# Self attention with unnormalised exponentials, their sums multiplied into the attention product

### What does this kernel compute?

```python
x_norm = _ln(x, norm1_w) * (1 + sc_msa) + sh_msa
# q, k, v = x_norm @ qkv_W; q and k rotated (rope), 16 heads of 32
def _attn(q, k, v, mask):
    s = jnp.einsum('bqhd,bkhd->bhqk', q, k) * scale
    s = jnp.where(mask, s, jnp.finfo(s.dtype).min)
    a = jax.nn.softmax(s, axis=-1)
    return jnp.einsum('bhqk,bkhd->bqhd', a, v)
x = x + g_msa * (_attn(q, k, v, attn_mask).reshape(b, s, d) @ attn_out_W)
```

### What does the change do?

The exponentials go to the transposes as they are. VectorE takes one reciprocal for each slot, of 8 sums, each spread over 32 columns; TensorE turns these two 128x128 tiles into the free half of the attention bank ahead of the products; VectorE copies them to SBUF and multiplies the attention product by them as it takes it out of PSUM, in place of ScalarE's copy. GpSimd's pass over the exponentials is gone. The rounding of the next norm to its high part moves from ScalarE to GpSimd, at the same steps. The semaphore counts follow.

```diff
--- before.py
+++ after.py
@@ -1162,7 +1162,8 @@
         sin_done, roped = count("sin_done", 8), count("roped", 8)
         qk_high, qk_low = count("qk_high", 8), count("qk_low", 8)
         stack_in = [count(f"stack_in{w}", 12 * NG, 16) for w in range(2)]
-        scored, masked, exped, inverted, probs_done = (count(x, 2 * HS) for x in ("scored", "masked", "exped", "inverted", "probs_done"))
+        scored, masked, exped = (count(x, 2 * HS) for x in ("scored", "masked", "exped"))
+        inverted, inv_out = (count(x, 2 * NG) for x in ("inverted", "inv_out"))
         turned, turned_out = count("turned", 2 * HS), count("turned_out", 2 * HS)
         attended, att_out = count("attended", 2 * NG), count("att_out", 2 * NG)
         projected, gated_done, added = count("projected", TT), count("gated_done", TT), count("added", TT)
@@ -1178,7 +1179,8 @@
         vals = [sb(f"vals{n}", [P, TT, D]) for n in range(2)]
         mask_add = sb("mask_add", [P, TT, S], BF16)
         scores = sb("scores", [P, 2, S])
-        low_score, sums, inv = sb("low_score", [P, PR]), sb("sums", [P, PR]), sb("inv", [P, PR])
+        low_score, sums = sb("low_score", [P, PR]), sb("sums", [P, 2, HG, 2])
+        inv, inv_rows = sb("inv", [P, 2, HG, HD]), sb("inv_rows", [P, S // 2])
         probs = sb("probs", [P, PR, S])
         probs_t = sb("probs_t", [P, HG, KC, S // 2])
         att = sb("att", [P, NG, S])
@@ -1343,7 +1345,7 @@
         @block.gpsimd
         def _(pool):
             pool.wait_ge(k.cleared, 1)
-            for q in (sin_done, roped, probs_done, added):
+            for q in (sin_done, roped, added):
                 pool.sem_inc(q.sem, q.credit)
             pool.wait_ge(rope_in, 16)
             sin = rope[:, 1, :].unsqueeze(1).broadcast_to([P, 2, S // 2])
@@ -1368,12 +1370,6 @@
                 pool.wait_ge(cos_done.sem, cos_done.at(b, i + 1))
                 pool.tensor_tensor(with_cos[:, w, :], with_cos[:, w, :], swapped[:, w, :], ALU.add).then_inc(roped.sem, 1)
 
-            def tail(b, s):
-                for n in (2 * s, 2 * s + 1):
-                    tile = probs[:, n % PR, :]
-                    wait_apart(pool, inverted.sem, inverted.at(b, n + 1))
-                    pool.tensor_scalar(tile, tile, inv[:, n % PR:n % PR + 1], 0.0, ALU.mult, ALU.add).then_inc(probs_done.sem, 1)
-
             def project_out(b, t):
                 if t == 0:
                     pool.wait_ge(res_in.sem, res_in.at(b, 1))
@@ -1382,12 +1378,18 @@
                 pool.wait_ge(added.sem, added.at(b, t + 1))
                 pool.dma_start(row(dst, b)[:, t, :], res[:, t, :]).then_inc(stored.sem, 16)
 
-            schedule(pool, nothing, nothing, 1, nothing, tail, nothing, nothing, nothing, dense_out, norm_in, norm, nothing, nothing, nothing, nothing, nothing, project_out, nothing)
+            def norm_high(b, ch):
+                if ch == 0:
+                    wait_apart(pool, dense_mm.sem, dense_mm.at(b, 0))
+                wait_apart(pool, norm_full.sem, norm_full.at(b, ch + 1))
+                pool.tensor_copy(by_tile(xh[:, ch, :]), in_place(bf, ch)).then_inc(nm.high.sem, 1)
+
+            schedule(pool, nothing, nothing, 1, nothing, nothing, nothing, nothing, nothing, dense_out, norm_in, norm, nothing, norm_high, nothing, nothing, nothing, project_out, nothing)
 
         @block.scalar
         def _(act):
             act.wait_ge(k.cleared, 1)
-            for q in (norm_full, value_out, exped, turned_out, att_out):
+            for q in (norm_full, value_out, exped, turned_out):
                 act.sem_inc(q.sem, q.credit + (KC if q is norm_full else 0))
 
             def norm_out(b, ch):
@@ -1397,12 +1399,6 @@
                 act.activation(in_place(bf, ch), by_tile(dense[ch % 2][:, :]), ACT.Identity, bias=bf["mod"][:, 1, ch, :],
                                scale=bf["mod"][:, 0, ch, :]).then_inc(norm_full.sem, 1)
 
-            def norm_high(b, ch):
-                if ch == 0:
-                    act.wait_ge(dense_mm.sem, dense_mm.at(b, 0))
-                act.wait_ge(norm_full.sem, norm_full.at(b, ch + 1))
-                act.copy(by_tile(xh[:, ch, :]), in_place(bf, ch)).then_inc(nm.high.sem, 1)
-
             def dense_out(b, kind, t, par):
                 if kind == "value":
                     u = DENSE.index((kind, t))
@@ -1410,12 +1406,14 @@
                     act.copy(vals[par][:, t, :], dense[u % 2][:, :]).then_inc(value_out.sem, 1)
 
             def head(b, s):
+                slot, r = s // HG, s % HG
                 act.wait_ge(turned.sem, turned.at(b, 2 * s - PR + 2))
+                if r == 0:
+                    act.wait_ge(inverted.sem, inverted.at(b, slot - 1))
                 for n in (2 * s, 2 * s + 1):
                     act.wait_ge(masked.sem, masked.at(b, n + 1))
-                    act.wait_ge(inverted.sem, inverted.at(b, n + 1 - PR))
                     act.activation(probs[:, n % PR, :], scores[:, n % 2, :], ACT.Exp, bias=low_score[:, n % PR:n % PR + 1], scale=-1.0,
-                                   accum_out=sums[:, n % PR:n % PR + 1]).then_inc(exped.sem, 1)
+                                   accum_out=sums[:, slot % 2, r, n % 2:n % 2 + 1]).then_inc(exped.sem, 1)
 
             def tail(b, s):
                 slot, r = s // HG, s % HG
@@ -1425,12 +1423,6 @@
                     act.wait_ge(turned.sem, turned.at(b, 2 * s + i + 1))
                     act.copy(probs_t[:, r, 2 * i:2 * i + 2, :], turn_ps[i][:, :].rearrange("p (c n) -> p c n", c=2)).then_inc(turned_out.sem, 1)
 
-            def attended_out(b, slot, par):
-
-                act.wait_ge(attended.sem, attended.at(b, slot + 1))
-                half = slot % 2 * (S // 2)
-                act.copy(att[:, slot // 2, half:half + S // 2], att_ps[:, 0:S // 2]).then_inc(att_out.sem, 1)
-
             def weights():
                 act.wait_ge(c.projected.sem, c.projected.at(B - 1, TT))
                 wt.high(act, 2 * KC, 3 * KC)
@@ -1443,13 +1435,13 @@
                         part = with_cos[rows, 1, :] if low else high_part[rows, 1, :].bitcast(F32)
                         act.dma_start(stacks[1][HD * n:HD * n + HD, r, :].bitcast(F32), part).then_inc(stack_in[1].sem, 16)
 
-            schedule(act, weights, nothing, LAG, head, tail, nothing, attended_out, nothing, dense_out, nothing, nothing, norm_out, norm_high, nothing, nothing, nothing, nothing, first_stack)
+            schedule(act, weights, nothing, LAG, head, tail, nothing, nothing, nothing, dense_out, nothing, nothing, norm_out, nothing, nothing, nothing, nothing, nothing, first_stack)
 
         @block.vector
         def _(dve):
             dve.wait_ge(k.cleared, 1)
             for q in (cos_done, shuffled, qk_high, qk_low,
-                      masked, inverted, gated_done):
+                      masked, inverted, inv_out, gated_done, att_out):
                 dve.sem_inc(q.sem, q.credit)
 
             dve.wait_ge(c.dense_out.sem, c.dense_out.at(B, KC))
@@ -1513,10 +1505,20 @@
                                              ALU.add, ALU.min, low_score[:, n % PR:n % PR + 1]).then_inc(masked.sem, 1)
 
             def tail(b, s):
-                for n in (2 * s, 2 * s + 1):
-                    dve.wait_ge(exped.sem, exped.at(b, n + 1))
-                    dve.wait_ge(probs_done.sem, probs_done.at(b, n + 1 - PR))
-                    dve.reciprocal(inv[:, n % PR:n % PR + 1], sums[:, n % PR:n % PR + 1]).then_inc(inverted.sem, 1)
+                slot, r = s // HG, s % HG
+                if r == HG - 1:
+                    dve.wait_ge(exped.sem, exped.at(b, 2 * s + 2))
+                    dve.wait_ge(attended.sem, attended.at(b, slot))
+                    dve.reciprocal(inv[:, :, :, :], sums[:, slot % 2, :, :].rearrange("p r j -> p j r").unsqueeze(3).broadcast_to([P, 2, HG, HD])
+                                   ).then_inc(inverted.sem, 1)
+
+            def attended_out(b, slot, par):
+
+                half = slot % 2 * (S // 2)
+                dve.wait_ge(attended.sem, attended.at(b, slot + 1))
+                dve.tensor_copy(inv_rows[:, :], att_ps[:, S // 2:S]).then_inc(inv_out.sem, 1)
+                dve.wait_ge(inv_out.sem, inv_out.at(b, slot + 1))
+                dve.tensor_tensor(att[:, slot // 2, half:half + S // 2], att_ps[:, 0:S // 2], inv_rows[:, :], ALU.mult).then_inc(att_out.sem, 1)
 
             def project_out(b, t):
                 if t == 0:
@@ -1527,7 +1529,7 @@
                 dve.wait_ge(added.sem, added.at(b, t - 1))
                 dve.tensor_tensor(gated[:, t % 2, :], out_bank(b, t)[:, :], gate[:, :], ALU.mult).then_inc(gated_done.sem, 1)
 
-            schedule(dve, weights, next_weights, 1, head, tail, nothing, nothing, nothing, dense_out, norm_in, norm, nothing, nothing, norm_low, qk_split, nothing, project_out, first_mask)
```

(6 more changed lines are left out.)

### What does the profiler show before the change?

How to read it: one execution, slowest core, us unless ns; L and a number is a source line. 1 busy time by engine, 2 the same in 40 slices (tenths; PEclk the granted TensorE clock), 3 DMA queues, 4 the chain that set the end, 5 groups by cost and what they waited for, 6 DMA issues and landing times. The chain is left out here.

```text
span 2601.3 us, 45341 instructions
## 1 busy us (share of the span) xinstructions
PE 2458.8 (95%) x13712; PEld 1832.1 (70%) x13712; DVE 1596.1 (61%) x4103; ACT 1242.8 (48%) x2684; POOL 1002.4 (39%) x1235
## 2 busy tenths in 40 slices
PE   7889999889999999999998899999999999999997
PEld 4557777567676667667675567776688888888885
DVE  3288788777766666676767477878644433443442
ACT  1155555358777787878778355454321111111110
POOL 0024445456656566665765334444301100110111
PEclk9999999999999999999999999999999999999998
DMA  9611222333333242323323113123411101110110
GB/s 275 175 58 61 82 75 83 110 107 93 79 93 107 57 116 66 89 77 97 103 74 110 43 43 107 62 85 100 132 61 54 53 9 44 52 52 0 52 37 17
DMA packets 129476, 207.43 MB, mean 80 GB/s; under 512 B 39902, under 2 KB 40671, under 8 KB 129263
## 3 DMA queue, kind: packets, MB, share of 16 engines
q1 hardware_dynamic: 118591, 170.77, 22.7%
q0 software_dynamic: 10240, 33.56, 3.5%
q10 hardware_dynamic: 432, 0.59, 0.1%
HBM read 115.87 MB, written 38.65 MB: 59 GB/s over the span
## 5 line engine op out<-in xcount | busy, mean ns | idle before, releaser
L1512 DVE CUSTOM_DVE_ANT_0 s_scores<-s_ps_score,s_mask_add 128x512 f32<-128x512 f32 x512 | 333.5, 685 | 249.5 <-PE s_ps_score L1595 239.0
L1375 POOL TENSOR_SCALAR s_probs<-s_probs,s_inv 128x512 f32<-128x512 f32 x512 | 348.8, 695 | 261.6 <-DVE s_inv L1519 260.9
L1417 ACT ACTIVATE s_probs<-s_scores,s_low_score 128x512 f32<-128x512 f32 x512 | 366.7, 721 | 67.8 <-DVE s_low_score L1512 49.1
L1426 ACT COPY s_probs_t<-s_ps_turn 128x512 f32<-128x512 f32 x512 | 272.3, 583 | 133.7 <-PE s_ps_turn L1605 133.6
L1780 ACT ACTIVATE m_hid<-m_ps_hid,m_b 128x512 f32<-128x512 f32 x128 | 88.3, 690 | 511.1 <-PE m_ps_hid L106 473.8
L873 POOL TENSOR_TENSOR x_probs<-x_probs,x_inv 128x308 f32<-128x308 f32 x256 | 198.3, 778 | 326.0 <-DVE x_inv L981 324.3
L1605 PEld LDWEIGHTS s_ps_turn<-ident,s_probs 128*128 128x128 f32 x2048 | 232.3, 141 | 107.8 <-POOL s_probs L1375 49.8
L1605 PE MATMUL s_ps_turn<-ident,s_probs 128*128 128x128 f32 x2048 | 272.7, 276 | 27.6 <-ACT s_probs_t L1426 23.5
L1809 DVE CAST m_hh<-m_hid 128x512 fp32r<-128x512 f32 x128 | 57.0, 445 | 360.8 <-ACT m_hid L1780 360.8
L923 ACT ACTIVATE x_probs<-x_scores 128x308 f32<-128x308 f32 x256 | 117.9, 461 | 333.9 <-DVE x_scores L993 333.7
L106 PE MATMUL m_ps_hid<-k_xh,k_w 128*128 128x512 f32 x768 | 251.9, 394 | 3.6 <-ACT m_hid L1780 2.4
(11 more groups left out here) (169 smaller groups left out, 5126.0 us busy)
## 6 DMA issues: line engine op xcount, KB each, us to landing
s_stack<-s_high_part SPq DMA_DIRECT2D x506, 64.0 KB, 2.0
x_after_cross<-k_res POOLq DMA_DIRECT2D x64, 256.0 KB, 2.4
norm_x<-x_after_cross SPq DMA_DIRECT2D x16, 1024.0 KB, 7.6
k_res<-x_after_cross SPq DMA_DIRECT2D x16, 1024.0 KB, 6.6
s_stack<-s_with_cos SPq DMA_DIRECT2D x253, 64.0 KB, 2.0
p_w<-L_xcond_adaLN_W SPq DMA_DIRECT2D x9, 1024.0 KB, 14.5
norm_x<-x SPq DMA_DIRECT2D x8, 1024.0 KB, 5.4
k_res<-x SPq DMA_DIRECT2D x8, 1024.0 KB, 5.3
```

What stands on the lines that cost most here:

```text
L1375: pool.tensor_scalar(tile, tile, inv[:, n % PR:n % PR + 1], 0.0, ALU.mult, ALU.add).then_inc(probs_done.sem, 1)
L1417: act.activation(probs[:, n % PR, :], scores[:, n % 2, :], ACT.Exp, bias=low_score[:, n % PR:n % PR + 1], scale=-1.0, accum_out=sums[:, n ...
L1426: act.copy(probs_t[:, r, 2 * i:2 * i + 2, :], turn_ps[i][:, :].rearrange("p (c n) -> p c n", c=2)).then_inc(turned_out.sem, 1)
L1512: dve.tensor_tensor_reduce(scores[:, n % 2, :], score_ps[n % 2][:, :], mask_add[:, 2 * half + n % 2, :], 1.0, BIG, ALU.add, ALU.min, low_s ...
```

### How long did it take before?

| what | value |
|---|---|
| time, median of 3 runs | 2602.94 us (2599.96 to 2603.51) |
| the profiled execution, its own time | 2603.0 us |
| span in its profile | 2601.3 us |
| TensorE (PE) busy | 2458.8 us, 95% of the span |
| VectorE (DVE) busy | 1596.1 us, 61% |
| ScalarE (ACT) busy | 1242.8 us, 48% |
| GpSimd (POOL) busy | 1002.4 us, 39% |
| mean granted TensorE clock, as a share of full speed | 0.982 |

### Did it help?

The edit cost 2.8% of the run time.

| | before | after |
|---|---|---|
| median | 2602.35 us (2599.96 to 2603.51, 4 runs) | 2675.21 us (2675.06 to 2675.28, 4 runs) |
| ratio to before | | 1.0281, 95% interval 1.0263 to 1.0299 |
| span in the profile | 2601.3 us | 2673.4 us |
| PE, DVE, ACT, POOL busy, us | 2458.8, 1596.1, 1242.8, 1002.4 | 2505.4, 1696.3, 1211.7, 673.3 |

The kernel became 2.8% slower. GpSimd lost a third of its work and ScalarE some; VectorE and TensorE gained.

A forecast was written before the change was run, and what follows sets the result against it. The prediction took TensorE to bound the kernel where the change acts. From 2603 us it added 20 for transposes, switch and longer stage end, and subtracted 17 for waits gone: 2606 us, 8 in 10 between 2588 and 2620.

The forecast's parts named there:

- TensorE bounds the stretch, other engines count by the idle time they leave it: In a self attention stretch TensorE is busy 191.08 of 200 us; work elsewhere counts only by idle time left to TensorE.
- VectorE trades small reciprocals for one wide reciprocal, a copy and a product per group, about even: Per group of four heads, VectorE swaps 150 ns reciprocals for one wide reciprocal, a copy and a product, about even.
- VectorE becomes the next limit in the two light steps (15 and 16) and keeps some waits alive: In two steps without dense work, VectorE becomes the next limit, keeping some of TensorE's waits; no separate size.
- Two transposes per slot, 17 us, nearly all on the path, and 3 for the switch and the end: TensorE gains 128 transposes, 0.13 us each, 17 us nearly all on the path; perhaps 3 us for switch and longer end.
- GpSimd's normalising pass was off the path; its removal alone brings next to nothing: GpSimd's pass takes 267.6 us in the window, but TensorE's matmuls waited 2.1 us for it; removal alone brings next to nothing.
- 16 to 20 us of TensorE's waits for ScalarE go: Of about 25 us TensorE waits over the stage for ScalarE's copies of turned probabilities, 16 to 20 us go.
- GpSimd's rounding of the next norm, which used to be ScalarE's, has slack: The next norm's rounding, 615 ns on ScalarE, moves to GpSimd, where it has slack behind the rope.
- The other side: Freed ScalarE and GpSimd remove nearly all TensorE waits, some 32 us against 18 added: 2589 us; faster by over 0.2%: 0.33.

### Why was the prediction wrong?

The prediction was 2606 us, 2588 to 2620; the kernel took 2675.21 us against 2602.35. (A batch of the self attention is 32 steps; a slot is four heads, 64 in the stage.) The main cause is the wide reciprocal. VectorE takes 1747 ns for 128x256 reciprocals, 64 times, and in steps with little TensorE work TensorE then waits for its masks. Added alone to the kernel before, this one instruction per slot made it 70.6 us slower (2670.61 against 2600.04 us); made narrow (128x8) in the changed kernel and spread by GpSimd, it gave 51.2 us back (2624.05 against 2675.21). Those 2624.05 us still lie above the predicted range, so this was not the only miss.

- *TensorE bounds the stretch, other engines count by the idle time they leave it.* The principle held and its use failed. It was read off a stretch of 200 us, in which the average (4.5% idle) hides steps in which TensorE has little to do. Steps 4 to 6 and 8 to 10 of a batch took the same time before and after; steps 15 to 18 grew from 13.45 to 16.14 us.
- *VectorE trades small reciprocals for one wide reciprocal, a copy and a product per group, about even.* This step failed. Only the small reciprocals were priced from a row; the wide one was taken to cost what other operations of its width do. The trade was 0.88 us for 2.59 us, 109 us of VectorE over the stage. The trace of before has reciprocals of one column alone (150 ns) and could not price it; the term needed a wide range of its own and had none. The runs show that the time grows with the columns: 150 ns for one, 197 for 8, 1747 for 256, which is 6.25 ns per column from 8 to 256 and 6.7 from 1 to 8, while a copy of 256 columns took 424 ns in all. The Trainium skill, page "VectorE: DVE Perf Modes", section "First, the fixed hardware budget", says that the reciprocal is an iterative divide in hardware, with a repeat count of 8; no run here shows how the engine divides.
- *VectorE becomes the next limit in the two light steps (15 and 16) and keeps some waits alive.* Right in direction, too small and too narrow. With reciprocals every fourth step, the light steps 25, 26 and 29 were caught too: 7.02 us before, 9.61 after, 6.98 with the narrow reciprocal.
- *Two transposes per slot, 17 us, nearly all on the path, and 3 for the switch and the end.* Right in size for the transposes: leaving them out of the kernel with the narrow reciprocal saved 16.1 us, and steps with an attention product had grown by 0.22 us. The 3 us were not isolated; with the narrow reciprocal the last batch and the end of the stage grew by 6.2 us, of which the transposes explain some 2.
- *GpSimd's normalising pass was off the path; its removal alone brings next to nothing.* TensorE waited 2.1 us for it in 700 us; nothing in the runs contradicts it, but no run removed it alone.
- *16 to 20 us of TensorE's waits for ScalarE go.* This term was mis-sized. In the changed kernel they fell in 700 us from 19.5 to 14.3 us only, beside 19.3 us more of waits for VectorE. Even with the narrow reciprocal, waits for ScalarE in 700 us fell from 19.5 to 9.1 us, and waits for VectorE's low parts of the norm rose from 2.0 to 8.7, so about 3.7 us net, some 5 over the stage. TensorE came earlier to a point at which VectorE was the last.
- *GpSimd's rounding of the next norm, which used to be ScalarE's, has slack.* Right beside the wide reciprocal: given back to ScalarE in the changed kernel, the time was 2676.88 against 2675.21 us. Beside the narrow one no run tested it, and there the first low part of a batch on VectorE took 0.79 to 0.87 us, where it took 0.69 beside the wide one.
- *The other side: 32 us of waits gone against 18 added, 2589 us.* The waits of the rows, 23.6 us in 700, are about 31 us over the stage, and the forecast itself had 20 added. The transposes did cost what was said; the waits did not go.
- *Not in the sum: the clock.* After some of the waits TensorE's granted clock fell from 2.4 to 1.2 GHz for some microseconds. The lower level held for 17.1 us of the stage before and 58.0 after, an estimate of up to 20 us of the loss, half the difference, and part of what the reciprocal and the transposes cost. With the narrow reciprocal it held for 27.3 us. No run changed the clock alone.

Shown by runs: the reciprocal (51 us when made narrow) and the transposes (16 us). Together that is 67 of the 73 us. The last 6 to 8 us were not taken apart by a run, and their cause stays open. They are not in the steps around the splitting of the next norm: with the narrow reciprocal steps 15 to 18 took 13.60 us against 13.45 before the change, a growth smaller than the 0.22 us of the transposes in step 15. In that kernel's profile the last batch and the end of the stage hold about 4 us of them.

### What carries over to other kernels?

Price an operation by its kind as well as its width: where the trace has a new operation in one size only, leave a wide range, and don't broadcast the input of an expensive operation when its result can be broadcast by a copy. Look for the limit step by step and not over a batch: an engine at 70% can be the last one in a few light steps, and work put there comes back as time. Here 1.55 us less of VectorE work per slot, 99 us in all, brought 51 us back, the TensorE clock included. An in-order wait costs little where the engine would have waited anyhow; moving the work behind it cost this kernel 60.5 us more. A run that leaves one thing out should be read step by step too: leaving out the transposes also moved a copy's source to SBUF and slowed it in one step of each batch.

### What did the runs show of the hardware?

- VectorE's reciprocal: 150 ns for one column (two in a row 0.22 us), 197 ns for 8, 1747 to 1753 ns for 256 (fp32), from both an SBUF tile of sums and one of reciprocals, each broadcast 32 times.
- GpSimd spread 8 columns to 256 in 395 ns, less than VectorE's 424 ns for a copy of 256 columns out of PSUM.
- VectorE's copy of such a tile from SBUF to SBUF, in the kernel without the transposes, took 0.25 to 0.39 us in 50 of its 64 places and 0.96 to 1.26 us in the other 14, all of them while GpSimd had a sum or product of two SBUF tiles under way, and until about 0.15 us past its end. The copy out of PSUM at the same places of the kernel with the transposes took 0.40 to 0.43 us in all 64.
- A pair of 128x128 fp32 transposes between other products added 0.22 us to its step, less than the 279 ns that one takes in the profile, since they overlap. The Trainium skill, page "TensorE: Matmul & The Clock Gate", section "Part 4: PE-mode transpose", gives about 275 ns for a 128x128 transpose in one kernel's context, and names bf16 for its figure in isolation; the fp32 ones here took 279, so the trace agrees.
- Waits of 0.7 to 0.8 us, three in 6 us, were followed by a stretch at 1.2 GHz, in which eight transposes took 1.91 us instead of 1.04. The same three waits one batch later were not.
